# The rows of 1/|xn| by a store and a spreading load instead of transposes on TensorE

## The edit

The row of a group is no longer made by four fp32 transposes of `ysc` (broadcast along the free axis) into a `tb` bank and a ScalarE copy. The sync queue stores the 128 x 4 columns to a row of 512 in memory, element by element, waits for that store, and loads the row spread over 128 partitions. These steps stand in the sync queue ahead of x tile 4G + 8 for G = 0 to 5, behind the last x tile for G = 6, and behind the constants, ahead of the last column sums of sequence 0, for G = 7.

```diff
@@ -49,8 +49,6 @@
         for n in range(32):
             if TRANSPOSE_AT[n] == N:
                 out.append(("T", n))
-                if n % 4 == 3:
-                    out.append(("R", n // 4))
         if N == COUNTERS_AT:
             out.append(("C", 0))
     out.append(("C", 1))
@@ -79,6 +77,7 @@
     idf = nc.dram_tensor("idf", [128, 128], F32, kind="ExternalInput")
     out = nc.dram_tensor("out", [NB, SEQ, D], F32, kind="ExternalOutput")
     cscr = nc.dram_tensor("cscr", [NB, SEQ], F32)
+    rscr = nc.dram_tensor("rscr", [NB, SEQ], F32)
 
     def sb(name, shape, dt=F32):
         return es.enter_context(nc.sbuf_tensor(name, shape, dt))
@@ -164,8 +163,8 @@
     norm_done = sem("norm_done")
     tp_done = sem("tp_done")
     xn_done = sem("xn_done")
-    rt_done = sem("rt_done")
-    rrow_done = sem("rrow_done")
+    st_r = sem("st_r")
+    ld_rrow = sem("ld_rrow")
     sim_done = sem("sim_done")
     rel_done = sem("rel_done")
     cs_done = sem("cs_done")
@@ -205,6 +204,17 @@
 
 
     def sync_program(e):
+        def r_row(G):
+
+            b, g = G // 4, G % 4
+            e.wait_ge(col_done, col(G, 7))
+            e.dma_start(out=rscr[b:b + 1, 512 * g:512 * (g + 1)].rearrange("o (i p) -> p (o i)", p=128),
+                        in_=ysc[:, G, 4:8], allow_slow_non_contiguous=True).then_inc(st_r, 16)
+            e.wait_ge(st_r, 16 * (G + 1))
+            src, _ = bass.broadcast_tensor_aps(rscr[b:b + 1, 512 * g:512 * (g + 1)],
+                                               rrow[b][:, 512 * g:512 * (g + 1)])
+            e.dma_start(out=rrow[b][:, 512 * g:512 * (g + 1)], in_=src).then_inc(ld_rrow, 16)
+
         def colsum_out(b, t):
 
             e.wait_ge(csev_done, b * 4 + t + 1)
@@ -233,6 +243,8 @@
 
         for n in range(32):
             b, st = n // 16, n % 16
+            if n >= NX and n % 4 == 0:
+                r_row(n // 4 - 2)
             if n >= NX:
                 e.wait_ge(norm_done, n - NX + 1)
             e.dma_start(out=xst[n % NX], in_=x[b, st * 128:(st + 1) * 128, :]).then_inc(ld_x[n % NX], 16)
@@ -241,10 +253,12 @@
                 e.dma_start(out=identf[:, :], in_=idf[:, :]).then_inc(ld_id, 16)
             if n in (17, 21, 27):
                 colsum_out(0, (17, 21, 27).index(n))
+        r_row(6)
         e.dma_start(out=w1c[:, :], in_=W1[:, :]).then_inc(ld_const, 16)
         e.dma_start(out=b1c[:, :], in_=b1[:, :]).then_inc(ld_const, 16)
         e.dma_start(out=fb1c[:, :], in_=fb1[:, :]).then_inc(ld_const, 16)
         e.dma_start(out=b2b[:, :], in_=b2bc).then_inc(ld_const, 16)
+        r_row(7)
         colsum_out(0, 3)
         for g in range(4):
             residual(g)
@@ -322,11 +336,6 @@
             e.copy(xnfm3[b][:, :, st * 128:(st + 1) * 128],
                    tb[TBN[("T", n)] % 2][:, :].bitcast(BF16).rearrange("p (c f) -> p c f", c=8)).then_inc(xn_done, 1)
 
-        def r_row(G):
-            e.wait_ge(rt_done, G + 1)
-            e.copy(rrow[G // 4][:, 512 * (G % 4):512 * (G % 4 + 1)],
-                   tb[TBN[("R", G)] % 2][:, :]).then_inc(rrow_done, 1)
-
         def counter_features(k):
             buf = cf[k % 3]
             e.wait_ge(ld_crow[k % 2], 16 * (k // 2 + 1))
@@ -364,7 +373,6 @@
             norm(n + 3)
             evict(n + 2)
             evict(n + 3)
-            r_row(G)
         e.wait_ge(ld_const, 64)
         counter_features(0)
         counter_features(1)
@@ -430,7 +438,7 @@
 
             t, q, c0, w = CHUNKS[i]
             N = b * NCH + i
-            e.wait_ge(rrow_done, 4 * b + t + 1)
+            e.wait_ge(ld_rrow, 16 * (4 * b + t + 1))
             e.wait_ge(sim_done, N + 1)
             e.scalar_tensor_tensor(out=vj[N % 4][:, 0:w], in0=sbank[N % 4][:, 0:w], scalar=0.0,
                                    in1=rrow[b][:, c0:c0 + w], op0=ALU.max, op1=ALU.mult,
@@ -519,8 +527,6 @@
             kind, i = TBU[use - 2]
             if kind == "T":
                 e.wait_ge(xn_done, i + 1)
-            elif kind == "R":
-                e.wait_ge(rrow_done, i + 1)
             else:
                 e.wait_ge(c16_done, i + 1)
 
@@ -533,18 +539,6 @@
                 inst = e.transpose(dst[:, dc * 128:(dc + 1) * 128],
                                    xntok[n % 3][:, dc * 128:(dc + 1) * 128], identbf[:, :])
             inst.then_inc(tp_done, 1)
-            if n % 4 == 3:
-                r_rows(n // 4)
-
-        def r_rows(G):
-
-            use = TBN[("R", G)]
-            tb_empty(use)
-            e.wait_ge(col_done, col(G, 7))
-            for i in range(4):
-                inst = e.transpose(tb[use % 2][:, 128 * i:128 * (i + 1)],
-                                   ysc[:, G, 4 + i:5 + i].to_broadcast([128, 128]), identf[:, :])
-            inst.then_inc(rt_done, 1)
 
         def chunk(b, i):
             t, q, c0, w = CHUNKS[i]
@@ -665,7 +659,7 @@
         colsum(2 * NCH - 1)
         e.wait_ge(ld_u1, 16)
 
-        e.wait_ge(rrow_done, 8)
+        e.wait_ge(xn_done, 32)
         e.wait_ge(c16_done, 1)
         project(0)
         e.wait_ge(fp_free, 2)
```

## The program it belongs to

```python
xn = layernorm(x)                                   # over the last axis
normed = xn * rsqrt(max(sum(xn * xn), 1e-12))
sim = einsum('bnd,bmd->bnm', normed, normed)
counter = sum(relu(sim), axis=-1)
counter = softplus(counter @ W1 + b1)               # W1: 1 x 1024
attn = concatenate([xn, counter], axis=-1) @ W2     # W2: 2048 x 1024
ffn = gelu((xn @ U1) @ V1 + b1) @ U2 @ V2 + b2       # rank 256, 4096 wide
out = x + attn + ffn
```

## The kernel as it stood

| what | value |
|---|---|
| time, median of 4 runs | 737.82 us (736.94 to 738.57) |
| profiled execution, its own time | 737.56 us |
| its span, slowest core (all cores) | 736.0 us (733.2 to 736.0) |
| busy: TensorE / ScalarE / VectorE / GpSimd | 667.3 / 350.0 / 180.2 / 89.8 us |
| granted TensorE clock, mean of the core | 0.979 |
| DMA traffic | 63.21 MB, mean 86 GB/s |

### Profiler output for the unedited kernel

One profiled execution on the slowest core, in us unless ns is written; L12 is line 12 of the kernel. 1 busy time (PEld: TensorE's weight loads), 2 busy tenths in 40 slices (PEclk: granted clock), 3 DMA queues, 4 the chain that ended last, 5 costly groups with the idle time before them and its releaser, 6 DMA issues.

```text
span 736.0 us, 10037 instructions; the slowest of 8 cores (733.2 to 736.0 us)
## 1 busy us (share of the span) xinstructions
PE 667.3 (91%) x3308; PEld 314.3 (43%) x3308; DVE 180.2 (24%) x456; ACT 350.0 (48%) x479; POOL 89.8 (12%) x59
## 2 busy tenths in 40 slices
PE   0786889799698999999999999999999999999997
PEld 0443444455243444444444444444444444444443
DVE  4673766633241111021011102101110210111021
ACT  1734244446706842780683278068337707503700
POOL 0040000008000012102201210220121022012000
PEclk9988999899899999999999999999999999999999
DMA  7589933518700023103302310330240031023002
GB/s 233 175 173 208 190 100 98 177 31 127 132 1 1 1 78 126 40 1 143 100 1 87 128 30 17 136 92 1 86 143 1 28 140 63 1 88 140 1 29 85
DMA packets 24297, 63.21 MB, mean 86 GB/s; under 512 B 2652, under 2 KB 7992, under 8 KB 24248
## 3 DMA queue, kind: packets, MB, share of 16 engines
q1 hardware_dynamic: 16024, 53.13, 21.7%
q0 software_dynamic: 8224, 9.44, 9.1%
HBM read 55.17 MB, written 16.79 MB: 98 GB/s over the span
## 4 chain that ended last, share of the span: by engine, by line
PE 84%; issue 4%; DVE 4%; ACT 4%; DMA 2%; DVEq 0%; SPq 0%; ACTq 0%
PE bank L623 15%; PE bank L613 15%; PE bank L642 15%; PE bank L636 15%; PE bank L558 13%; PE bank L601 4%; PE bank L648 4%; PE bank L533 2%; PE bank L575 1%; DMA cs<-csum 1%; DVE bst L389 1%; DMA w2sb<-x 1%; DVE bst L390 1%; ACT xnfm L322 1%; ACT pfm L316 1%
## 5 line engine op out<-in xcount | busy, mean ns | idle before, releaser
L378 ACT ACTIVATE vj<-bank,fb1c 128x512 bf16<-128x512 f32 x256 | 173.7, 687 | 77.2 <-PE bank L613 74.7
L623 PE MATMUL bank<-vj,u2sb 128*128 128x512 bf16 x512 | 150.9, 379 | 10.8 <-ACT vj L378 9.7
L613 PE MATMUL bank<-pfm,v1sb 128*128 128x512 bf16 x512 | 149.6, 379 | 0.2 <-issue 0.2
L558 PE MATMUL bank<-xnfm 128*128 128x512 bf16 (+3 forms) x640 | 139.7, 367 | 2.4 <-ACT xnfm L322 2.4
L302 POOL TENSOR_TENSOR xo<-xo,b2b 128x1024 f32<-128x1024 f32 x32 | 75.1, 2357 | 434.9 <-DMA xo<-x 434.9
L642 PE MATMUL bank<-w2sb,cf 128*128 128x512 bf16 x512 | 121.0, 379 | 0.0
L636 PE MATMUL bank<-w2sb,xnfm 128*128 128x512 bf16 x512 | 121.0, 379 | 0.0
L510 DVE TENSOR_TENSOR xo<-bank,xo 128x512 f32<-128x512 f32 x64 | 44.3, 692 | 203.8 <-PE bank L648 203.8
L558 PEld LDWEIGHTS bank<-xnfm 128*128 128x128 bf16 x640 | 61.9, 102 | 63.0 <-issue 15.2
L378 ACT ACT_TABLE_LOAD x7 | 9.0, 1283 | 167.7 <-PE bank L613 167.7
L623 PEld LDWEIGHTS bank<-vj,u2sb 128*128 128x128 bf16 x512 | 49.0, 98 | 74.9 <-issue 19.5
(11 more groups left out here) (55 smaller groups left out, 260.6 us busy)
## 6 DMA issues: line engine op xcount, KB each, us to landing
w2sb<-x SPq DMA_DIRECT2D x32, 512.0 KB, 5.7
xo<-x SPq DMA_DIRECT2D x32, 512.0 KB, 3.6
out<-xo SPq DMA_DIRECT2D x32, 512.0 KB, 2.6
w2sb<-W POOLq DMA_DIRECT2D x8, 512.0 KB, 15.6
v1sb<-V POOLq DMA_DIRECT2D x4, 512.0 KB, 17.6
u2sb<-U POOLq DMA_DIRECT2D x4, 512.0 KB, 34.1
crow<-cscr SPq DMA_DIRECT2D x8, 256.0 KB, 5.5
u1sb<-U POOLq DMA_DIRECT2D x1, 512.0 KB, 7.3
```

Source lines behind the costliest of these rows:

```text
L378: e.activation(out=vj[n % 4][:, :], in_=hbank[n % 3][:, :], func=AFT.Gelu_apprx_tanh, scale=1.0, bias=fb1c[:, fc:fc + 1]).then_inc(gelu_do ...
L558: inst = e.matmul(sbank[N % 4][:, 0:w], a[:, dc * 2048 + q * 128:dc * 2048 + (q + 1) * 128], a[:, dc * 2048 + c0:dc * 2048 + c0 + w], star ...
L613: inst = e.matmul(hbank[n % 3][:, :], v1sb[:, c * 4096 + fc * 128:c * 4096 + (fc + 1) * 128], pfm[k % 2][:, c * 512:(c + 1) * 512], start= ...
L623: inst = e.matmul(qbank[rc][:, :], u2sb[:, fc * 256 + rc * 128:fc * 256 + (rc + 1) * 128], vj[n % 4][:, :], start=(fc == 0), stop=(fc == 31))
```

## Timing with the edit

The edit cost 12.5% of the run time.

The changed kernel takes 830.23 us (median of 7 runs, 829.01 to 832.03) against 738.01 us for the kernel before in the same comparison: a ratio of 1.1251, 95% interval 1.1234 to 1.1267, some 92 us slower. The prediction was 735.4 us with a range of 732.0 to 740.5. In nine of the 17 runs of the kernel before that stand beside four of the six experiments, some cores had a lower granted clock (0.95 in place of 0.98) and the time was 745 to 748 us, which makes these four ratios about 0.6% too low. Differences are therefore taken to its other runs: 738.2 us for these four, 738.6 us for the pieces 64 bytes apart and for the later wait.

A forecast was written before the change was run, and what follows sets the result against it. The similarity stage's chain of waits was taken to run mostly through TensorE's chunk matmuls. Savings of 3.6 and 0.6 us against 1.8 us lost gave -2.4 us: 735.4 us, range 732.0 to 740.5.

The forecast's parts named there:

- 2.3 us for each store of r: Sync queue: landing time taken from a similar 8 KB store; with a 5.5 us spread, row some 8 us after column.
- The x loads behind it come later, with slack I judge enough: Sync queue, x loads behind row 0's store: they come later, but slack was judged enough; no time in the sum.
- the late rows: Similarity stage, row 0: arrives at 28 us against first rectification at 30.0 us, in time, barely; no loss booked.
- the late column sums: Batch 0's last column-sum transfer, behind row 7: 151.8 us against rectification started at 150.6 us, a loss of 1.2 us.
- 0.6 us of slower clock: Perhaps 0.6 us lost to a slower clock, added to the 1.2 us at row 7, making 1.8 us.
- under 3 us after its column: Similarity stage, kernel before: how soon a row was said to follow its column, against some 8 us after the change.
- 3.6 us of TensorE: Similarity stage: saving from six of eight transpose groups standing between chunks, at most 4.3 us, taken as 3.6 us.
- 0.6 us of ScalarE: Similarity stage: saving from the last of eight copies, ahead of the counter features, the only one on the path.
- The other side: Sync queue stalls on four-byte stores; row 0 and column sums each 3 us later, TensorE's clock drops: about 741 us; slower 0.26.

The follow-up runs named there:

- the pieces 64 bytes apart: Changed kernel with each four-byte piece of the store 64 bytes from the next, zeros from b2 in the spread: 745.81 us, ratio 1.0086 to the kernel before.
- the later wait: Changed kernel with each spread and its wait issued one group later, after four more x tiles (last: after two counter rows): 825.88 us, ratio 1.1172.

## Review

### Why the prediction was wrong

- **The store was priced by one that is not like it.** The forecast took 2.3 us for each store of r, from a store of 8 KB whose pieces are 512 bytes. The store of r is 512 pieces of four bytes, side by side. The first took 17.5 us from its issue, with almost nothing else in flight, and the fourth 35 us, behind x tiles and weights; the sync queue waited 166 us for the eight. This is the main cause of the 92 us: with the same 512 pieces of four bytes put 512 bytes apart, and zeros loaded for the rows, the first store took 2.3 us, just the price that had been assumed, and the kernel 743.0 us, 4.9 us over the kernel before; with the stores and their waits left out, zeros loaded again, it took 739.2 us, 1.0 us over. Four values as one piece of 16 bytes gave 756.3 us, 18 us over.

  That the store is cut into single elements could be read from the diff: the destination's last step is 128 elements, and the source's four values go to four places. With the stores alone added to the kernel before, the packets under 512 bytes rose from 2652 to 6876, by 528 for each of the eight stores. The Trainium skill (DMA: Bandwidth & Descriptors, Rules for kernel authors) says that a non-contiguous last dimension becomes one descriptor per element; the trace agrees, with 528 packets for 512 elements. The same page of the Trainium skill (Specifications) puts the size for full rate at 512 bytes and says that below it the DMA engines read, modify and write back; small size alone did not cost much here, since lone four-byte pieces landed in 2.3 us. Whether it is such writing back of neighbouring bytes that the crowded store waits for, no run here shows.

- **"The x loads behind it come later, with slack I judge enough" failed.** The delay was put at nothing; the slack was named but not measured. VectorE's wait for x tiles grew from 6.8 to 49.3 us and that for column sums from 9.0 to 34.3; the waits for rows came to 38.9. With the old transposes kept, so that rows were on time, and only the stores added, the kernel took 808.2 us: 70 of the 92 us come from what stands behind the store in the queue. The other 22 us are left for the late rows, by subtraction only.

- **The late rows were put at nothing, the late column sums at 1.2 us and 0.6 us of slower clock.** The first rectification was to have its row at 28 us, barely in time for 30.0; it started at 41.3 us after waiting 12.6 us for the row, and TensorE, idle since 34 us, ran the next chunks at a granted clock of 0.50 (1.2 GHz). Chunk matmuls took 155.0 us in place of 139.7. That a row came under 3 us after its column in the kernel before was a misreading, with no part in the sum: the first was copied at 26.8 us with its column ready at 16.9, the last at 174.8 with its column ready at 144.0, since the transposes stood in TensorE's order.

- **The gain was not there either.** 3.6 us of TensorE and 0.6 us of ScalarE were booked as saved. With transposes and copies gone and no store in the way no gain could be measured: 739.2 us against 738.2 for the kernel before, the second stage begun at 221.3 us in place of 219.6 in the two profiles (the first column came 1 us later there too), and TensorE's three waits on ScalarE and VectorE 4.7 us longer. TensorE's time in that stage was taken as time on the path. That the statistics, normalising and eviction set the pace often enough to take it back is the likely reason; the eight spreads were in that run too, and what they cost was not parted from it.

- **The other side was named and priced at 741 us.** It had four-byte stores that land in 5 us or more behind x and weight loads, and passed 3 us of that on, once for the first row and once for the column sums. The direction was right, the reason only in part: the first store took 17.5 us with nothing ahead of it. Not priced was that six of the eight stores stand ahead of four x tiles each and the last ahead of the column sums, so that the delays add up: stores of r make up 16% of the span in the chain that ended last.

### What to carry to other kernels

Price a transfer by a row with the same pieces, their size and whether they lie side by side, not by one with the same bytes; a store that scattered 512 single elements into one short row of memory took 17.5 us here, against 2.3 us for the same elements set 512 bytes apart and 1.5 us for four to a piece. Then ask what stands behind it on its queue: moving the wait away does not help while the transfers behind it are held up with it (825.9 us against 830.2). And time taken off an engine need not come off the kernel: 4.2 us booked for TensorE and ScalarE gave nothing that could be measured.

### What the runs showed of the hardware

- 512 four-byte pieces written side by side go through the DMA engines within about 1 us (528 packets, DMA share 0.25 from 18 to 19 us), and the store reports 16 us later with a DMA share of 0.00 for most of the time between. With the same pieces 64 bytes apart a store reports 2.7 us after its issue, 512 bytes apart 2.3 us.
- While such a store is out, later transfers of the same queue stand still though next to nothing else moves: four x tiles issued from 19.3 us, with the wait moved behind them, moved almost nothing until 30 us and most of their data only after 37 us.
- Transfers of GpSimd's queue go on beside such a store, but slowly. While the changed kernel's fourth store was out and its packets had gone through, from 116 to 124 us, that queue (q0) moved 0.16 MB of weights; in the kernel before it moved 0.92 MB in 8 us (74 to 82 us), in packets of the same 512 bytes. So it is not shown that only the store's own queue is held up. The two lines (packets, MB, share of 16 engines), after and before:

```profile
q0 software_dynamic: 317, 0.16, 132.6%
```

```profile
q0 software_dynamic: 1819, 0.92, 95.8%
```

- Behind weights and x tiles even the store with pieces 512 bytes apart took 14.3 us; that kernel as a whole lost 4.9 us.
